# Partial results of attention summed by GpSimd's transfers, and the last three heads' last block turned by matmul

### What does this kernel compute?

```python
q = (x @ Wq.T).reshape(d, n, h)      # d = 128 "heads", n = 3327 tokens, h = 8
k = (x @ Wk.T).reshape(d, n, h)
v = (x @ Wv.T).reshape(d, n, h)
a = jnp.einsum('dnh,dmh->dnm', q, k) * scale
a = softmax(a + adj + adj, axis=2)
out = jnp.einsum('dnm,dmh->dnh', a, v)
out = out.reshape(n, h * d)          # the order in memory is (d, n, h): rows of the output
return out @ Wo.T                    # mix tokens and heads
```

### Which lines change?

The borders of the chunks move, and they are gathered in the order 3, 0, 1, 2. For chunks 3, 0 and 1 only the first of the four partial results is loaded by SyncE's queue; GpSimd issues three transfers that add the others to it, one per turn, from three turns after the chunk is complete. Chunk 2 is loaded whole and summed by VectorE in the last turn. The last block of heads 13, 14 and 15 isn't stored: its accumulator is copied into `late`, whose other columns are zero or are loaded from memory, and a matmul with a matrix `pick` sums its four strips and turns it, straight into the place of these rows in `turned`. There is one product with `wo` over all 416 rows in place of two (336 and 80), and one store of the output. Two buffers of the aggregation move into a free part of the adjacency buffer.

```diff
-CUTS = (0, 128, 256, 337, OUT_ROWS + 1)
-JOIN_AFTER = 3
-EARLY_OUT = CUTS[-2] - 1
+CUTS = (0, 128, 256, 352, OUT_ROWS + 1)
+LATE_HEADS = tuple(range(OWN - 3, OWN))
+LATE_FIRST = [d * N + (BLOCKS - 1) * NB for d in LATE_HEADS]
+LATE_TOKENS = N - (BLOCKS - 1) * NB
+LATE_ROWS = 4
+assert all(at % P + LATE_TOKENS <= LATE_ROWS * P for at in LATE_FIRST)
+GATHER_ORDER = (3, 0, 1, 2)
+ADD_AFTER = 3
...
-        h = s.sb("h", [P, C, F])
-
+        spare_adj = keep["adj"][0][:].rearrange("p c n -> p (c n)")[:, PAIR * (EARLY_PIECES - KINDS.count("p")) * NB:]
+        h = spare_adj[:, 0:C * F].rearrange("p (j f) -> p j f", f=F)
         x_sb = keep["joined_rows"][:, 0:C * F].rearrange("p (j f) -> p j f", f=F)
         a = [s.sb(f"a{side}", [P, C, LOCAL]) for side in range(2)]
-        pair = [s.sb("pair", [P, PAIR, LOCAL]),
+        pair = [spare_adj[:, C * F:C * F + PAIR * LOCAL].rearrange("p (k t) -> p k t", t=LOCAL),
...
+            for at in LATE_FIRST:
+                runs_of, width = 5, LATE_TOKENS // 5
+                assert runs_of * width == LATE_TOKENS
+                sp.dma_start(bass.AP(o_d, at, [[OUT_TOK, TILES * VW], [width, runs_of], [1, width]]),
+                             keep["ones"][0:TILES * VW, 0:width].unsqueeze(1).to_broadcast([TILES * VW, runs_of, width])).then_inc(ones_stored, 16)
...
+        late_turn = len(turns) - len(LATE_HEADS)
+        assert [turn[:2] for turn in turns[late_turn:]] == [(BLOCKS - 1, d) for d in LATE_HEADS]
+        late = keep["late"]
+
         assert (BLOCKS - 1) % 2 == 1
-        spare = adj[0][:].rearrange("p c n -> p (c n)")
-        raw = [spare[:, i * TILES * VW * P:(i + 1) * TILES * VW * P].rearrange("p (w t) -> p w t", t=P) for i in range(2)]
-        gathered = range(len(CUTS) - 2)
-        done_turn = [plan.first_turn[-1] + (CUTS[c + 1] * P - 1) // N for c in gathered]
-        assert done_turn[-1] + JOIN_AFTER == len(turns) - 1
+        raw = adj[0][:].rearrange("p c n -> p (c n)")[:, 0:TILES * VW * P].rearrange("p (w t) -> p w t", t=P)
+
+        def ready_turn(c):
+
+            last = 0
+            for row in range(CUTS[c], CUTS[c + 1]):
+                for at in range(row * P, min((row + 1) * P, OWN * N)):
+                    d, token = divmod(at, N)
+                    t = plan.first_turn[min(token // NB, BLOCKS - 1)] + d
+                    if t < late_turn:
+                        last = max(last, t)
+            return last
+
+        ready = [ready_turn(c) for c in range(len(CUTS) - 1)]
+        added_up, raw_chunk = GATHER_ORDER[:-1], GATHER_ORDER[-1]
...
+                if t >= late_turn:
+                    continue
                 sp.wait_ge(kept, t + 1)
                 width = min(w, N - b * NB)
                 for tile in range(TILES):
                     sp.dma_start(bass.AP(o_d, tile * VW * OUT_TOK + d * N + b * NB, [[OUT_TOK, VW], [1, width]]),
                                  o[t % 2][32 * tile:32 * tile + VW, 0:width]).then_inc(stored[t % 2], 16)
-                for c in gathered:
-                    if t == done_turn[c] + 1:
-
+                if t == plan.first_turn[-1]:
+                    sp.wait_ge(late_zero, 1)
+                    for i, at in enumerate(LATE_FIRST):
+                        first, off = at // P * P, at % P
+                        for lo, hi in ((0, off), (off + LATE_TOKENS, LATE_ROWS * P)):
+                            for tile in range(TILES):
+                                sp.dma_start(late[STRIP * tile:STRIP * tile + VW, i, lo:hi],
+                                             bass.AP(o_d, tile * VW * OUT_TOK + first + lo, [[OUT_TOK, VW], [1, hi - lo]])).then_inc(keep["late_loaded"], 16)
+                for c in GATHER_ORDER:
+                    if t == ready[c]:
                         for i in range(2):
-                            sp.wait_ge(stored[i], STORES * ((t - 1 - i) // 2 + 1))
-                        if c >= len(raw):
-                            sp.wait_ge(keep["joined"], c - len(raw) + 1)
-                        load_rows(sp, o_d, c, raw[c % len(raw)], keep["gathered"][c % len(raw)])
-            for i in range(2):
-                sp.wait_ge(stored[i], STORES * ((len(turns) + 1 - i) // 2))
+                            sp.wait_ge(stored[i], STORES * ((t + 2 - i) // 2))
+                        if c == raw_chunk:
+                            load_rows(sp, o_d, c, raw, raw_loaded)
+                        else:
+                            r0, r1 = CUTS[c], CUTS[c + 1]
+                            sp.dma_start(keep["whole"][c][0:r1 - r0],
+                                         bass.AP(o_d, r0 * P, [[P, r1 - r0], [OUT_TOK, VW], [1, P]])).then_inc(gathered[c], 16)
+            sp.wait_ge(keep["late_loaded"], 16 * 2 * TILES * len(LATE_FIRST))
...
+            def add_tile(c, tile):
+
+                r0, r1 = CUTS[c], CUTS[c + 1]
+                pool.wait_ge(gathered[c], 16)
+                if tile > 1:
+                    pool.wait_ge(tiles_added[c], 16 * (tile - 1))
+                pool.dma_start(keep["whole"][c][0:r1 - r0],
+                               bass.AP(o_d, tile * VW * OUT_TOK + r0 * P, [[P, r1 - r0], [OUT_TOK, VW], [1, P]]),
+                               accum_op=ALU.add).then_inc(tiles_added[c], 16)
+
             for n in range(plan.n):
                 b = turns[n // S][0]
                 if plan.is_product[n]:
@@ -727,13 +775,10 @@
                     pool.wait_ge(exped, plan.exped(n))
                     pool.tensor_tensor(slot(n), slot(n), adjacency(n), ALU.mult).then_inc(multiplied, 1)
                 if n % S == S - 1:
-                    for c in gathered:
-                        if n // S == done_turn[c] + JOIN_AFTER:
-                            pool.wait_ge(keep["gathered"][c % len(raw)], 16 * (c // len(raw) + 1))
-                            r, rows = CUTS[c + 1] - CUTS[c], raw[c % len(raw)]
-                            pool.tensor_tensor(rows[0:r, 0:2 * VW], rows[0:r, 0:2 * VW], rows[0:r, 2 * VW:4 * VW], ALU.add).then_inc(keep["half_joined"], 1)
-                            pool.wait_ge(keep["half_joined"], c + 1)
-                            pool.tensor_tensor(keep["whole"][c][0:r], rows[0:r, 0:VW], rows[0:r, VW:2 * VW], ALU.add).then_inc(keep["joined"], 1)
+                    for c in added_up:
+                        tile = n // S - ready[c] - ADD_AFTER + 1
+                        if 1 <= tile < TILES:
+                            add_tile(c, tile)
...
             def keep_turn(t):
                 dve.wait_ge(used, plan.used_turn(t))
+                w = turns[t][2]
+                if t >= late_turn:
+                    i = t - late_turn
+                    off = LATE_FIRST[i] % P
+                    dve.tensor_copy(late[:, i, off:off + LATE_TOKENS], acc[t % 2][:, 0:LATE_TOKENS]).then_inc(kept, 1)
+                    return
                 if t >= 2:
                     dve.wait_ge(stored[t % 2], STORES * (t // 2))
-                w = turns[t][2]
                 dve.tensor_copy(o[t % 2][:, 0:w], acc[t % 2][:, 0:w]).then_inc(kept, 1)
 
             for i in range(2):
@@ -817,9 +867,17 @@
                                              op0=ALU.mult, op1=ALU.add).then_inc(added, 1)
                 if step == S - 1 and t:
                     keep_turn(t - 1)
-                    for c in gathered:
-                        if t == done_turn[c] + JOIN_AFTER + 1:
-                            divide_rows(dve, c, keep)
+                    if t == 2:
+                        dve.memset(late[:], 0.0).then_inc(late_zero, 1)
+                    for place, c in enumerate(added_up):
+                        if t == min(ready[c] + ADD_AFTER + TILES, len(turns) - 1):
+                            dve.wait_ge(tiles_added[c], 16 * (TILES - 1))
+                            divide_rows(dve, c, place, keep)
+            rows = CUTS[raw_chunk + 1] - CUTS[raw_chunk]
+            dve.wait_ge(raw_loaded, 16)
+            dve.tensor_tensor(raw[0:rows, 0:2 * VW], raw[0:rows, 0:2 * VW], raw[0:rows, 2 * VW:4 * VW], ALU.add).then_inc(half_joined, 1)
+            dve.wait_ge(half_joined, 1)
+            dve.tensor_tensor(keep["whole"][raw_chunk][0:rows], raw[0:rows, 0:VW], raw[0:rows, VW:2 * VW], ALU.add).then_inc(keep["joined"], 1)
             keep_turn(len(turns) - 1)
...
-                for c in gathers:
-                    load_rows(sp, o_d, c, raw[c], loaded[c])
-                for i, (a, b) in enumerate(spans):
-                    sp.wait_ge(added, i + 1)
-                    sp.dma_start(out[:, a:b], result[:, a:b]).then_inc(stored, 16)
-                sp.wait_ge(stored, 16 * len(spans))
+                if again:
+                    for c in chunks:
+                        load_rows(sp, o_d, c, raw[c], loaded[c])
+                sp.wait_ge(added, 1)
+                sp.dma_start(out, result[:]).then_inc(stored, 16)
+                sp.wait_ge(stored, 16)
 
         @block.tensor
         def _(pe):
             with runs(pe):
```

(138 more changed lines are left out.)

1 line of the change is left out of this document (added).

### What does the profiler show before the change?

The page is one execution under the profiler, slowest core; times in us unless marked ns, Lnnn a source line. Parts: engine busy times, 40 slices in busy tenths (PEclk is TensorE's granted clock), DMA queues, the critical chain, the costliest instruction groups (busy, mean ns, idle before and its releaser), DMA issues. The chain is left out here.

```text
span 1445.3 us, 48963 instructions; the slowest of 8 cores (1434.8 to 1445.3 us)
## 1 busy us (share of the span) xinstructions
PE 1351.5 (94%) x20981; PEld 797.1 (55%) x20981; DVE 1291.4 (89%) x1455; ACT 1308.6 (91%) x1039; POOL 1056.4 (73%) x544
## 2 busy tenths in 40 slices
PE   6897999899999999999999999999999999998785
PEld 3444565556556665566556555566556655664443
DVE  6787999899989999999999998999999999998863
ACT  5177999999999999999999999999999999997650
POOL 0045887688878888788778887888788887879860
PEclk9999999999999999999999999999999999999876
DMA  9886443344433444344434443344434443252421
GB/s 296 272 219 166 129 120 110 89 117 125 114 104 104 115 117 127 79 116 126 129 79 113 129 125 90 105 127 115 114 92 115 116 127 89 70 144 63 126 62 35
DMA packets 98754, 173.75 MB, mean 120 GB/s; under 512 B 32824, under 2 KB 70108, under 8 KB 97764
## 3 DMA queue, kind: packets, MB, share of 16 engines
q1 hardware_dynamic: 98532, 170.55, 42.6%
HBM read 155.03 MB, written 15.47 MB: 118 GB/s over the span
## 5 line engine op out<-in xcount | busy, mean ns | idle before, releaser
L855 ACT ACTIVATE at_sum<-at_sum 128x2496 f32<-128x2496 f32 (+1 forms) x387 | 883.9, 2284 | 0.3 <-DVE at_sum L816 0.3
L755 PE MATMUL at_score<-heads_q,heads_k 128*32 128x416 bf16 (+1 forms) x13416 | 803.0, 342 | 29.0 <-ACT at_single L850 9.2
L755 PEld LDWEIGHTS at_score<-heads_q,heads_k 128*32 128x32 bf16 x13416 | 531.1, 142 | 439.3 <-issue 260.7
L778 PE MATMUL at_acc<-at_sum,heads_v 128*9 128x416 f32 (+1 forms) x4644 | 683.7, 513 | 11.0 <-ACT at_sum L855 10.9
L728 POOL TENSOR_TENSOR at_single<-at_single,heads_adj 128x832 f32<-128x832 f32 (+1 forms) x260 | 507.4, 1970 | 134.1 <-ACT at_single L850 134.1
L816 DVE SCALAR_TENSOR_TENSOR at_sum<-heads_adj,at_score 128x832 f32<-128x832 f32 (+1 forms) x585 | 558.9, 1007 | 40.7 <-PE at_score L755 33.7
L728 POOL TENSOR_TENSOR at_single<-at_single,at_adj 128x832 f32<-128x832 f32 x256 | 505.5, 1996 | 120.0 <-ACT at_single L850 120.0
L816 DVE SCALAR_TENSOR_TENSOR at_sum<-at_adj,at_score 128x832 f32<-128x832 f32 x576 | 555.1, 1017 | 35.2 <-PE at_score L755 27.7
L850 ACT ACTIVATE at_single<-at_score 128x832 f32<-128x832 f32 x516 | 433.1, 861 | 25.9 <-PE at_score L755 25.9
L778 PE MATMUL at_acc<-at_single,heads_v 128*9 128x416 f32 (+2 forms) x2580 | 410.1, 444 | 10.0 <-POOL at_single L728 10.0
L778 PEld LDWEIGHTS at_acc<-at_sum,heads_v 128*9 128x9 f32 x4644 | 160.0, 91 | 77.8 <-ACT at_sum L855 52.5
(11 more groups left out here) (109 smaller groups left out, 256.2 us busy)
## 6 DMA issues: line engine op xcount, KB each, us to landing
heads_k<-k_parts_scratch SPq DMA_DIRECT2D x129, 468.0 KB
heads_adj<-adj_t SPq DMA_DIRECT2D x52, 416.0 KB, 5.4
at_adj<-adj_t SPq DMA_DIRECT2D x52, 416.0 KB, 5.3
heads_v<-v_scratch SPq DMA_DIRECT2D x129, 117.0 KB
heads_q<-q_parts_scratch SPq DMA_DIRECT2D x128, 58.5 KB
attended_scratch<-at_o SPq DMA_DIRECT2D x448, 14.6 KB
pr_w<-w SPq DMA_DIRECT2D x6, 512.0 KB, 8.6
ag_a<-a_in SPq DMA_DIRECT2D x2, 1329.0 KB, 22.8
```

What stands on the lines that cost most here:

```text
L755: last = pe.matmul(score[n % SCORES][row:row + STRIP, parity, 0:w], keys[:, PAIR * plan.pair[step] + parity, row:row + STRIP], q[t % KQV][ ...
L778: last = pe.matmul(acc[t % 2][row:row + VW, a:a + w // cuts], v[t % KQV][:, PAIR * plan.pair[n % S] + parity, :], slot(n)[:, parity, a:a + ...
L855: act.activation(tile, tile, ACT.Exp).then_inc(exped, 1)
```

### How fast was the old version?

| what | us |
|---|---|
| time, median of 3 runs | 1450.6 (1447.56 to 1452.1) |
| the profiled execution: its time | 1447.04 |
| the profiled execution: span of the slowest core | 1445.3 |
| busy: PE / DVE / ACT / POOL | 1351.5 / 1291.4 / 1308.6 / 1056.4 |
| last copy of an accumulator (L803): start, duration | 1400.01, 0.59 |
| last chunk's product with wo (L938): start, duration | 1427.80, 7.12 |
| last VectorE instruction (L1015): start, duration | 1435.84, 0.14 |

### Faster or slower?

New time over old: 0.9889, so faster.

| what | before | after |
|---|---|---|
| time, median | 1450.6 us | 1433.7 us |
| ratio of the times | | 0.9889 (0.9866 to 0.9911) |
| profiled execution: time / span of the slowest core | 1447.0 / 1445.3 | 1431.9 / 1429.8 |
| mean of 8 cores: first copy of an accumulator starts at | 136.8 | 138.8 |
| from there to the last copy ahead of the last block's 16 turns | 1089.1 | 1089.8 |

The kernel is 16 to 17 us faster. The tail gives 9.6 us, the last block 7.2; the 0.7 us ahead of it is one turn of 10.4 us in place of 9.5, in which VectorE clears `late` (1.34 us).

A forecast was written before the change was run, and what follows sets the result against it. It took ScalarE to set the last block's pace, held up by GpSimd's waits and sums, and TensorE's chain to set the tail. 17 us from the block plus 10 from the tail: 1450.6 - 27 = 1424 us, range 1413 to 1441.

The forecast's parts named there:

- The tail gains 10 us: After the attention: the tail, 34.3 us from the last store's issue to the last product's end, becomes 23.5; 10 us taken.
- An issue of some 2 us costs nearly nothing, as GpSimd has 1.7 us a turn to spare: Last block: GpSimd's slack, 3.35 us in 20, about 1.7 a turn, nearly covers issuing one adding transfer a turn.
- GpSimd's waits and sums lose ScalarE 22 us: Last block: GpSimd's waits for chunks and sums make TensorE's products late; ScalarE loses 8.1 + 7.9 + 6.0 = 22 us.
- 17 of the 22 us recovered, the rest lost to issues, transfers and a SyncE queue that gets 24 more small loads: Last block: taking the sums off GpSimd's arithmetic wins back 17 of ScalarE's 22 us; issues, transfers and SyncE's queue cost the rest.
- The feared large price of an issue and its 1458 us: Last block: building a transfer's lists holds GpSimd near 8 us, nine times; 40 us lost against 32 won; slower had 0.06.
- The halved clock, its smaller danger: Tail: at half TensorE's clock the whole product takes 23 us instead of 11.5, and the time is 1435; no own chance.

### Why was the prediction right in direction and too high in size?

The forecast was 27 us less, 17 of them in the last block and 10 in the tail. Measured were 16 to 17 less.

The main cause of the gain is in two parts. After the attention, the load and the sum of the last chunk no longer stand between TensorE's products: the tail falls from 45.8 to 36.2 us in the mean of the cores. In the kernel before with nothing changed but this load cut to a quarter and this sum left out it fell to 36.4, and the kernel from 1448.7 to 1441.5 us. In the last block, GpSimd no longer waits for a chunk and sums it, 9.7 to 12.4 us at a stretch, but issues adding transfers of 1.4 to 1.8 us: two turns of 16.8 to 24.5 us fall to 9.5. That is worth 19.2 us a core, of which the change itself gives back 12.0. With GpSimd's arithmetic put back into the new kernel the block took 168.0 us in place of 161.9, so all but 1.1 of the 7.2 us that the block gained hang on the transfers. (It sums three chunks in the block, the kernel before two. The ratios of the times, 0.9912 and 0.9889, have intervals that overlap; the turns of one profiled execution each show the difference.)

**"The tail gains 10 us" was right, 9.6 in the mean, in part by luck.** The prediction added up TensorE's work from the barrier on and got 23.5 us (its terms add up to 23.3); from the end of the last copy to the end of the product it came out as 24.6. Its terms were off in both ways, and in part cancelled: 3.4 for the transposes and not 4.5, 4.9 for the late matmuls and not 4.5, 13.7 for the whole product and not 11.5, as it starts at the lower level of the clock (granted 0.53 between 1400 and 1410 us). It was right to lay out TensorE's chain and not to subtract the 18.8 us that the last chunk's load and sum took; with the load cut to a quarter and the sum left out of the kernel before the tail lost only 9.4. Of these 9.4 us 3.3 are the clock's: the product over the last chunk's 80 rows took 3.81 us in place of 7.12.

**"An issue of some 2 us costs nearly nothing, as GpSimd has 1.7 us a turn to spare" was right.** With all nine transfers left out of the new kernel every turn but one stayed as it was; the one, in which a head's values come late, was 2.0 us shorter in the mean of the cores. The Trainium skill, "DMA: Bandwidth & Descriptors", section "Anatomy of one DMA — SWDGE (gpsimd) path", calls the generation of descriptors small and says that many can be emitted before it shows. The traces agree: an issue of 585 rows of 512 B took 1.4 to 1.6 us, and one of 1152 rows 1.7 to 1.8.

**"GpSimd's waits and sums lose ScalarE 22 us" was right in size, and in cause in the main:** in the mean of the cores the long turns of before add up to 19.2 us over 9.55 a turn. The cause was put to the test in two ways. With GpSimd's arithmetic back in the new kernel (the load issued two turns ahead and ready in time, a hold of 8.0 us) a turn took 14.0. With the divisions of the kernel before two turns later, so that VectorE waits for no sum, the long turns stayed at 15.2 to 19.0 and 16.1 to 16.8, and the time at a ratio of 1.0002. So 15.5 of the 19.2 us are GpSimd's hold, and 3.7 came with VectorE's wait and division in the same turn. A part of the hold, 1.8 to 4.6 us of each, was a wait for a load that had been issued only one turn ahead; a load issued sooner, with nothing else changed, wasn't tried.

**The step that failed is "17 of the 22 us recovered, the rest lost to issues, transfers and a SyncE queue that gets 24 more small loads".** The rest, 5 us there, was 12.0, and most of it was of a kind that the prediction didn't have. In the mean of the cores:

- The two divisions within the block: 3.0 and 3.4 us. Before they were nearly free, done while the products were missing. Now they stand in turns in which VectorE, busy 19.2 of 20 us, has 0.4 us a turn to spare. With each division cut from 128 columns to one, in the new kernel, these turns fell from 12.0 to 13.6 us to 10.9. In the kernel before, with nothing changed but the divisions moved two turns on, the turn that the first of them came to was 12.0 to 13.6 us long.
- The last turn, 9.2 us in place of 6.7, as its copy stands on VectorE behind a division and the sum of chunk 2: 2.5 us. With the division cut to one column the turn took 8.0 to 8.2; with a whole division and no sum in it, in the kernel before with the divisions two turns later, it took 6.3. So the sum is the larger part.
- The late head load: 2.8 us, 4.4 to 6.3 on the four cores that have it. This one was named in the prediction, with no price of its own. With the 24 loads spread over three turns this turn was 9.5 to 9.6 us on every core, and the kernel took 1429.8 us.
- 0.3 us of small delays, beside 0.7 us ahead of the block, where VectorE clears `late`.

So 19.2 less 12.0 leaves 7.2 in the block, less 0.7 ahead of it, where 17 was forecast. The feared large price of an issue and its 1458 us didn't come. The halved clock, its smaller danger, did, for the first 4.3 of the 13.7 us of the product.

### What carries over to other kernels?

Work that is taken from a stalled stretch may have been free there: before a stall is counted as won, list what other engines did during it, and price that against the slack of the engine in a normal turn, not against zero. In this kernel an operation on an engine off the critical path cost its uninterrupted length less some slack (2.5 to 3.9 us, where nothing else stood in the turn), so pieces of 1.4 to 1.8 us cost nothing and two of 9.5 to 13.3 cost 8.4 and 7.0 in the mean. A load that such an engine waits for is part of that length: look at when it is issued, not at when its data are complete. A tail is priced by the chain that remains, TensorE's here, not by the pieces of the old chain that go.

### What did the runs show of the hardware?

**A VectorE operation with two inputs in SBUF and GpSimd's products exclude each other, for a whole instruction and at times over several.** The multiplication of a division takes 1.22 us with GpSimd idle, 1.95 to 2.2 beside its products, and with 8 columns instead of 1024 still 1.93: it ends with GpSimd's instruction. Operations with one SBUF input didn't wait: VectorE's sums of a score in PSUM and the adjacency took 1.0 us each beside the same products, and the reciprocal 0.95. The other way round, two of GpSimd's products took 4.87 us beside a whole division, and 3.93 elsewhere. The Trainium skill, "SBUF — State Buffer", section "SBUF: two separate sides", calls the pair of ports that they share an exclusive lock, which an operation of VectorE with two SBUF inputs contends for against a GpSimd operation that reads SBUF, and which is held for the whole instruction; the traces agree where the multiplication waits for one product. In the kernel before, slowest core, VectorE's wait ran over four products in a row:

```profile
1363.01 0.95 DVE L868 RECIPROCAL all_inv<-all_joined_rows 128x128 f32<-128x128 f32 x1 [4.45 <-POOL all_joined_rows L736]
1363.99 7.64 DVE L870 TENSOR_TENSOR all_joined_rows<-all_joined_rows,all_inv 128x1024 f32<-128x1024 f32 x1
```

and GpSimd beside it:

```profile
1362.87 7.69 POOL L728 TENSOR_TENSOR at_single<-at_single,at_adj 128x832 f32<-128x832 f32 x4
```

The multiplication ends at 1371.6, 1.1 us after the fourth product, and that turn took 24.5 us where other cores, with 1.95 us for it, had 16.8 to 19.8. In the kernel before with the last chunk's load cut, two more cores had a multiplication of 7.64 us there, with turns of 25.0 and 23.6. Why only some fall into it wasn't tried.

**TensorE's clock in the tail follows what it did just before.** After a wait of 6.3 us, eight transposes and a wait of 0.8 us, 32 matmul records of 80 columns took 7.12 us in the kernel before. Where a product of 9.31 us ended just ahead of the transposes, with the last chunk's load cut and its sum left out, they took 3.81. The granted clock (the number after the engines' busy times) was 0.50 and 1.00:

```profile
1427.80:1434.90 7.10, 7.10 (x33) 6.90 (x33) 0.00 (x0) 0.00 (x0) 0.00 (x0) 0.50 0.07 24
```

```profile
1427.10:1430.90 3.80, 3.79 (x33) 3.65 (x33) 0.00 (x0) 0.00 (x0) 0.00 (x0) 1.00 0.12 45
```

Behind matmuls of nine columns the product over 416 rows ran its first 4.3 us at 0.69 us a record, with a granted clock of 0.53 (close to the lower level, 1.2 of 2.4 GHz), and the later ones at 0.35, with 1.00. Whether the small matmuls are the reason wasn't tried.
